# A CIN kernel on one core: another order of loads and first instructions in its opening

### What does this kernel compute?

```python
def _cin_forward(x, ws, bs):
    b, m, D = x.shape
    prev = x
    logit = []
    for k in range(len(ws)):
        h = prev.shape[1]
        z = jnp.einsum('bmd,bhd->bdmh', x, prev).reshape(b, D, m * h)
        t = jnp.einsum('bdc,co->bdo', z, ws[k]) + bs[k]
        t = jnp.transpose(t, (0, 2, 1))
        norm = jnp.sqrt(jnp.sum(t * t, axis=(-2, -1), keepdims=True))
        t = t / norm
        logit.append(t)
        prev = t
    return jnp.sum(jnp.concatenate(logit, axis=1), axis=-1)
```

### Which lines change?

SyncE issues the x rows of tile 0 first. Layer 0's weights, the biases and the identity are issued by ScalarE, which then takes one square root of a column of ones (into a new tile, spare) and counts w0_queued up; SyncE waits for this before it issues layer 1's weights. Layer 2's weights are issued behind the x rows of tile 1, which wait for acc0 of tile 0. TensorE runs 24 matmuls of ones on ones into acc12 before it waits for the weights of layer 0.

```diff
--- before.py
+++ after.py
@@ -25,6 +25,7 @@
 ADDS = GROUPS - 2
 PRODUCT_SLOTS = 8
 Z0_FIRST = 4
+WARM_UPS = 24
 
 
 TURN_AT = 5
@@ -85,6 +86,7 @@
         wl = sb("wl", [128, 2, FIELDS, UNITS], f32r)
         bias = sb("bias", [128, 3])
         ones = sb("ones", [128, 128])
+        spare = sb("spare", [128, 1])
         ssq = sb("ssq", [128, TB])
         usum = [None, sb("usum1", [128, TB]), sb("usum2", [128, TB])]
         rroot = sb("rroot", [128, TB])
@@ -104,6 +106,7 @@
         x0_loaded = sem("x0_loaded")
         xrow_loaded = [sem("xrow_loaded0"), sem("xrow_loaded1")]
         w0_loaded = sem("w0_loaded")
+        w0_queued = sem("w0_queued")
         ws_loaded = [[sem(f"ws_loaded{k}_{n}") for n in range(len(PARTS))] for k in (1, 2)]
         bias_loaded = sem("bias_loaded")
         identity_loaded = sem("identity_loaded")
@@ -181,31 +184,18 @@
                 sp.dma_start(bass.AP(out.tensor, (i + layer * TILES) * (128 * TB), [[TB, 128], [1, TB]]),
                              outb[:, layer, :]).then_inc(out_stored[layer], 16)
 
-            k3 = PER_K * (K0 - 1)
-            sp.dma_start(w0s[0:PER_K * FIELDS, 0:K0 - 1, :],
-                         w0a[0:k3].rearrange("(j r) h o -> (r h) j o", r=PER_K)).then_inc(w0_loaded, 16)
-            sp.dma_start(w0s[0:LAST_K0, K0 - 1, :], w0a[k3:].rearrange("r h o -> (r h) o")).then_inc(w0_loaded, 16)
-            sp.wait_ge(w0t_zeroed, 1)
-            sp.dma_start(w0t[0:PER_K * FIELDS, 1:K0 - 1, :],
-                         w0b[PER_K:k3].rearrange("(j r) h o -> (r h) j o", r=PER_K)).then_inc(w0_loaded, 16)
-            sp.dma_start(w0t[0:LAST_K0, K0 - 1, :], w0b[k3:].rearrange("r h o -> (r h) o")).then_inc(w0_loaded, 16)
-            sp.dma_start(w0t[FIELDS:PER_K * FIELDS, 0, :],
-                         w0b[1:PER_K].rearrange("r h o -> (r h) o")).then_inc(w0_loaded, 16)
-            load_x0(0)
-            for k, b in enumerate((b0, b1, b2)):
-                sp.dma_start(bias[:, k:k + 1], b.rearrange("(o a) -> o a", a=1)).then_inc(bias_loaded, 16)
-
             def load_weights(k, w):
                 for n, (a, b) in enumerate(PARTS):
                     sp.dma_start(ws[:, k, a:b, :], w[:, a:b, :]).then_inc(ws_loaded[k][n], 16)
 
+            load_x0(0)
+            sp.wait_ge(w0_queued, 1)
             load_weights(0, w1)
             load_xrow(0)
-            sp.dma_start(identity[:], eye).then_inc(identity_loaded, 16)
+            sp.wait_ge(acc0_ready, 1)
+            load_x0(1)
             load_weights(1, w2)
             load_xrow(1)
-            sp.wait_ge(acc0_ready, 1)
-            load_x0(1)
             store(0, 0)
 
             for i in range(TILES):
@@ -339,6 +329,23 @@
                 a, b = PARTS[n]
                 nc.scalar.activation(wh[:, k, a:b, :], ws[:, k, a:b, :], ACT.Copy).then_inc(wh_ready, 1)
 
+            k3 = PER_K * (K0 - 1)
+            nc.scalar.dma_start(w0s[0:PER_K * FIELDS, 0:K0 - 1, :],
+                                w0a[0:k3].rearrange("(j r) h o -> (r h) j o", r=PER_K)).then_inc(w0_loaded, 16)
+            nc.scalar.dma_start(w0s[0:LAST_K0, K0 - 1, :],
+                                w0a[k3:].rearrange("r h o -> (r h) o")).then_inc(w0_loaded, 16)
+            act.wait_ge(w0t_zeroed, 1)
+            nc.scalar.dma_start(w0t[0:PER_K * FIELDS, 1:K0 - 1, :],
+                                w0b[PER_K:k3].rearrange("(j r) h o -> (r h) j o", r=PER_K)).then_inc(w0_loaded, 16)
+            nc.scalar.dma_start(w0t[0:LAST_K0, K0 - 1, :],
+                                w0b[k3:].rearrange("r h o -> (r h) o")).then_inc(w0_loaded, 16)
+            nc.scalar.dma_start(w0t[FIELDS:PER_K * FIELDS, 0, :],
+                                w0b[1:PER_K].rearrange("r h o -> (r h) o")).then_inc(w0_loaded, 16)
+            for k, b in enumerate((b0, b1, b2)):
+                nc.scalar.dma_start(bias[:, k:k + 1], b.rearrange("(o a) -> o a", a=1)).then_inc(bias_loaded, 16)
+            nc.scalar.dma_start(identity[:], eye).then_inc(identity_loaded, 16)
+            act.wait_ge(ones_set, 1)
+            nc.scalar.activation(spare[:], ones[:, 0:1], ACT.Sqrt).then_inc(w0_queued, 1)
             act.wait_ge(bias_loaded, 48)
             for n in range(len(PARTS)):
                 round_weights(0, n)
@@ -609,6 +616,8 @@
                     nc.tensor.matmul(to, pl[k][:, rows], high, start=False, stop=True).then_inc(inner_ready[e], 1)
 
             pe.wait_ge(ones_set, 1)
+            for n in range(WARM_UPS):
+                nc.tensor.matmul(acc12[:, 0:128], ones[:], ones[:], start=True, stop=True)
             pe.wait_ge(w0_summed, 2)
             for j in range(K0):
                 layer0(0, j)
```

### What does the profiler show before the change?

The page is one execution under the profiler, slowest core; times in us unless marked ns, Lnnn a source line. Parts: engine busy times, 40 slices in busy tenths (PEclk is TensorE's granted clock), DMA queues, the critical chain, the costliest instruction groups (busy, mean ns, idle before and its releaser), DMA issues. The chain is left out here.

```text
span 2041.0 us, 35234 instructions
## 1 busy us (share of the span) xinstructions
PE 1981.2 (97%) x8576; PEld 1558.3 (76%) x8576; DVE 1779.1 (87%) x6001; ACT 1562.2 (77%) x5388; POOL 1721.6 (84%) x1441
## 2 busy tenths in 40 slices
PE   3999999999999999999999999999999999999997
PEld 2777777777777777777777777777777777777776
DVE  4988988889888889888898888898888998888998
ACT  3777777777777777777777777787777777777776
POOL 1989888898888888888888888888888988888876
PEclk9999999999999999999999999999999999999999
DMA  7100111101111101111011111011110111110100
GB/s 192 37 20 23 39 40 40 37 5 39 39 40 37 24 19 40 39 40 37 5 38 39 40 37 28 15 40 39 40 37 10 33 39 40 38 33 10 40 2 2
DMA packets 52288, 71.13 MB, mean 35 GB/s; under 512 B 16353, under 2 KB 22098, under 8 KB 52082
## 3 DMA queue, kind: packets, MB, share of 16 engines
q1 hardware_dynamic: 52082, 68.89, 14.2%
HBM read 67.30 MB, written 1.57 MB: 34 GB/s over the span
## 5 line engine op out<-in xcount | busy, mean ns | idle before, releaser
L332 ACT ACTIVATE products<-inner,xrow 128x128 f32<-128x128 f32 x4992 | 1422.9, 375 | 411.0 <-PE inner L609 389.0
L488 DVE SCALAR_TENSOR_TENSOR part<-inner,xrow,part 128x128 f32<-128x128 f32 x4608 | 1302.0, 339 | 177.5 <-PE inner L609 167.0
L607 PE MATMUL inner<-wh,ph 128*128 128x512 f32 (+1 forms) x2560 | 1099.4, 429 | 21.3 <-DVE part L488 15.4
L245 POOL TENSOR_TENSOR wide<-wide,products 128x512 f32<-128x512 f32 (+1 forms) x768 | 947.4, 1250 | 112.6 <-ACT products L332 104.9
L608 PE MATMUL inner<-wl,ph 128*128 128x512 f32 (+1 forms) x2560 | 989.8, 387 | 0.0
L609 PE MATMUL inner<-wh,pl 128*128 128x512 f32 (+1 forms) x2560 | 989.0, 386 | 0.0
L607 PEld LDWEIGHTS inner<-wh,ph 128*128 128x128 f32 x2560 | 481.4, 188 | 173.9 <-DVE part L488 72.3
L608 PEld LDWEIGHTS inner<-wl,ph 128*128 128x128 f32 x2560 | 482.4, 188 | 127.5 <-issue 52.2
L609 PEld LDWEIGHTS inner<-wh,pl 128*128 128x128 f32 x2560 | 480.8, 188 | 93.5
L245 POOL TENSOR_TENSOR wide<-products 128x512 f32<-128x512 f32 x256 | 328.3, 1299 | 146.5 <-ACT products L332 144.2
L232 POOL TENSOR_TENSOR x<-x,xa 117x512 f32<-117x512 f32 (+1 forms) x220 | 282.8, 1305 | 41.2 <-DMA x<-x 41.2
(11 more groups left out here) (33 smaller groups left out, 531.8 us busy)
## 6 DMA issues: line engine op xcount, KB each, us to landing
x<-x SPq DMA_DIRECT2D x64, 546.0 KB
x<-x SPq DMA_DIRECT2D x32, 468.0 KB
xa<-x SPq DMA_DIRECT2D x32, 234.0 KB
ws<-w SPq DMA_DIRECT2D x8, 512.0 KB, 15.1
xrow<-xr SPq DMA_DIRECT2D x32, 78.0 KB, 1.8
out<-outb SPq DMA_DIRECT2D x96, 16.0 KB, 1.4
ws<-w SPq DMA_DIRECT2D x2, 448.0 KB, 14.7
w0s<-w0a SPq DMA_DIRECT2D x1, 351.0 KB
```

The lines of the kernel that those rows point to most:

```text
L245: nc.gpsimd.tensor_tensor(sum_, before, products[:, (pair * GROUPS + g) % PRODUCT_SLOTS, cols], ALU.add).then_inc(adds, 1)
L332: ins = nc.scalar.activation(products[:, num % PRODUCT_SLOTS, cols], inner[POOL][num % ACT_SLOTS][:, cols], ACT.Copy, scale=xrow[i % 2][:, ...
L488: ins = nc.vector.scalar_tensor_tensor(to, source, scalar, sum_, ALU.mult, ALU.add)
L607: nc.tensor.matmul(to, ph[k][:, rows], high, start=True, stop=False)
```

### What were the times without the change?

| | |
|---|---|
| median of 3 runs | 2043.25 us (2042.4 to 2043.42) |
| profiled execution's own time | 2042.84 us |
| its span in the profile | 2041.0 us |
| mean granted clock of TensorE | 0.996 |
| TensorE (PE) busy | 1981.2 us, 97% |
| VectorE (DVE) busy | 1779.1 us, 87% |
| GpSimd (POOL) busy | 1721.6 us, 84% |
| ScalarE (ACT) busy | 1562.2 us, 77% |

### What happened to the run time?

| | before | after |
|---|---|---|
| median of 10 runs | 2043.08 us (2042.31 to 2044.19) | 2047.76 us (2046.72 to 2050.03) |
| profiled execution's own time | 2042.84 us | 2048.15 us |
| its span | 2041.0 us | 2046.4 us |
| mean granted clock | 0.996 | 0.990 |

What follows compares the result with a forecast made beforehand. TensorE, busy for 97% of the span beyond the first 60 us, was taken as the bound, so only the opening counts: 2043.25 - 2.2 (earlier x) + 1.7 (grown stall), about 2042.7 us, range 2038.5 to 2047.0.

Steps and rivals of the forecast that it cites:

- the sum's second term: TensorE's turn 4 pause before tile 1: its stall for the second x load and layer 2's weights grows, adding 1.7 us.
- The first term: Opening of tile 0: x issued 2.3 us earlier lands near 19.5 instead of 21.69 us, gaining 2.2 us.
- The second x load keeps its 16.1 us with the weights queued behind it: Tile 1's x load: comes 2.2 us earlier with acc0, layer 2's weights queued behind it; 16.1 us seen with nothing beside.
- When ScalarE goes on: Turn 2: ScalarE wants layer 2's weights at 41.1 us, gets them near 46.3, stands about 5 us; TensorE reaches turn 4 near 48.6.
- The clock behind the pause: Clock fall, priced only before layer 0 because the ones matmuls end early; part of the slower case of about 2049 us.
- The steady state: Beyond the first 60 us nothing changes; TensorE is busy for 97% of the span there.
- The dropped table load: Opening, ScalarE: the second table load, 1.28 us at 31.91, lies beside VectorE's remainders ending at 32.9; counted as nothing.
- The 24 ones matmuls at the start: Opening, TensorE: they end long before x lands; counted as nothing.
- the strongest way to slower: Queues share, layer 2's 2.5 MB (about 7 us) delays second x, clock falls before layer 0: about 2049 us; slower 0.16.

### Why was the prediction wrong?

The main cause of the loss is that layer 2's weights (and with them the 78 KB of xrow rows of tile 1) were issued behind the x rows of tile 1 instead of well ahead of them. With that part alone added to the old kernel it took 2049.74 us against 2042.79 us; with that part alone taken out of the changed kernel it took 2042.17 us against the 2047.76 us of the full change.

I forecast 2042.7 us, no change, and the time was 2047.76 us, outside my range. The step that failed is the sum's second term, the 1.7 us for the grown pause of TensorE in turn 4. Measured from the first inner matmul to the third of VectorE's reductions of merged sums, where the difference has settled, it was 6.3 us (65.65 us instead of 59.38 us). The wait for layer 2's weights was named; that the second x load would itself be slower, and that TensorE would come out of the pause at half clock, was not in the sum. The first term failed too, in the same direction: 2.2 us of gain were forecast and 1.0 us was measured. Together they give the 5.3 us by which the profiled kernel was longer (6.3 - 1.0).

The term did not follow from its own places either. I had TensorE reach turn 4 at 48.6 us with 0.7 us of matmuls still to do, so layer 0 of the next tile at 49.3 us; moved forward by the gain of 2.2 us alone it would stand at 46.5 us (48.67 - 2.2). That is 2.8 us and not 1.7 us, and with it the sum would have been about 2043.9 us.

- **The gain of issuing x first.** I said x would land near 19.5 us and 2.2 us would be gained. It was used at 20.67 us and 1.0 us was gained in the profiled execution. From issue to use x took 19.9 us beside layer 0's weights, against 18.6 us behind them. Issued 2.3 us earlier, it gave 1.3 us of that back, which I put down to the transfers beside it; no run isolates it. The gain of 1.0 us is that of one pair of traces: in the six traces with x issued first the first inner matmul starts at 36.85 to 38.11 us, in the two with the old opening at 37.87 and 38.48 us. Layer 0's weights moved from 5.99 to 18.76 us. They were not late, but close to being so. In the end, with the order of the later loads restored, all of this was worth 0.6 us against the kernel before, inside the measurement's interval.
- **The second x load keeps its 16.1 us with the weights queued behind it.** This was the wrong assumption behind the second term. x took 18.6 us in the changed kernel and 18.4 to 18.7 us in the four other traces with the weights behind it, and 15.9, 16.1 and 16.7 us in the three without. So it took 1.7 to 2.9 us longer with these weights, and the xrow rows of tile 1, issued behind it in the same queue. The old trace already had a row of that kind: its first x load, with 2.5 MB of layer 1's weights issued behind it from 7.60 us on, took 18.6 us. I read that time as the price of standing behind layer 0's weights. The Trainium skill, "DMA: Bandwidth & Descriptors", Queues, rings and completion order, says that each DMA engine takes the descriptors of one ring in order, and that a transfer's completion count waits for all earlier writes of that engine. By its first half alone, x would have landed as without the weights; the traces do not bear that reading out, and no run here shows which part of the path was shared, nor what the weights in another queue would do.
- **When ScalarE goes on.** I put the first part of layer 2's weights at 46.3 us, about 1.1 us behind an x at 45.1 us (47.27 - 2.2). It came at 49.78 us, 0.8 us behind x at 48.98 us. The gap between the two was nearly right, but the weights were 3.5 us late and x 3.9 us: 2.5 us from the slower load, 1.4 us from an issue at 30.37 us instead of 29.0 us. ScalarE had had these weights at once before and now stood 7.14 us for them. TensorE went on at 51.81 us, where I had 48.6 us, and its pause was 6.95 us instead of 2.32 us.
- **The clock behind the pause.** I priced it only as a rival and only before layer 0. It fell in the long pause, and TensorE ran at 0.51 of its speed from 51.5 to 57.5 us; before, the pause of 2.32 us left it at 1.00. With 30 more ones matmuls in the pause the granted clock stayed at 1.00, and the way from the first inner matmul to the third reduction shortened by 1.2 us of the 6.3 us that it had grown. These ones matmuls themselves held TensorE up by about 1.0 us at the end of the pause, so my estimate for the half clock is up to about 2.2 us. The median moved by only 0.6 us (2047.19 us), which the runs do not resolve.
- **The two waits do not add.** I held ScalarE's wait for the cause of the pause and x for its neighbour. When the roundings were moved to turns 8 to 16 the kernel no longer waited for the weights on ScalarE, and it still took 2047.82 us; with the same late roundings and the old order of loads it took 2042.94 us. So with the late roundings the order of the loads is enough for 4.9 us without any wait of ScalarE, and x, which took 18.7 us instead of 16.7 us, is the only load that TensorE's work is seen to wait for there (3.64 us). It is 2.0 us more until TensorE reaches layer 0 of the next tile, and then 5.65 us of TensorE at half clock (50.95 to 56.6 us, no pause in them), which by count is up to 2.8 us; this share was not isolated by a run of its own, and at least 0.5 us of the 5.3 us by which these two traces differ at the third reduction stays unassigned. What ScalarE's wait would cost with an undelayed x was not tried.
- **What was right.** The steady state carried the difference unchanged, though it settled by 103 us and not by the 60 us that I had set: 5.25 us at the third reduction (97.25 us of the old trace), 5.31 us at the last. The dropped table load lay beside VectorE's remainders (31.91 to 33.19 us, the remainders to 32.95 us), and I counted nothing for it; no run took it out alone, but the whole of the new opening, with the old order of the later loads, gave no more than the unresolved 0.6 us. The Trainium skill, "ScalarE: Activation LUTs", What ACT_TABLE_LOAD costs, gives about 1.28 us for the load itself, and the trace has 1.28 us. The 24 ones matmuls at the start gave nothing that the runs resolve: without them the changed kernel took 2048.23 us. The rival that I called the strongest way to slower, queues that share and a clock that falls, ended near the truth, but in part by luck: it had layer 2's weights cost about 7 us of queue and the second x came 2.5 us later, and the clock that fell to some effect was that of the later pause. I had given slower only 0.16.

The ledger of the profiled executions, in TensorE's time: 1.0 us gained up to the first inner matmul. From there to layer 0 of the next tile 16.40 us instead of 10.80 us, 5.6 us lost: 4.6 us of it are the longer pause (6.95 - 2.32), the other 1.0 us came with the last matmuls of the turn, which now stood behind the pause and ran at half clock (1.44 us, 51.81 to 53.25 us). Another 0.7 us were lost up to the third reduction. The sum is 5.3 us.

### What carries over to other kernels?

Moving a load "behind" a more urgent one does not make the urgent one immune: here it took 18.6 us instead of 16.1 us. Ask when the moved load's first reader wants it, and price the urgent load at the duration that a trace shows with the same volume behind it. A load that is issued long before its reader and keeps nobody waiting is best left there: layer 2's weights, issued from 15.20 us and wanted at 43.31 us, were such a load. Where the late load makes TensorE wait longer than before, look at the granted clock of the windows behind the wait, since the price may not end with it; a slow stretch ahead of a wait can cost nothing (5.3 us at 0.50 ahead of the wait for x, with layer 2's weights issued early again, and 59.39 us to the third reduction against 59.38 us).

### What did the runs show of the hardware that was not expected?

- The x load of 1.8 MB took 16.1 us without the weights behind it and 18.6 us with 2.5 MB issued behind it in the same queue, and this held over three traces without the weights behind it (15.9 to 16.7 us) and five with them (18.4 to 18.7 us). The first x load took 18.6 us behind 0.76 MB and 19.9 us beside them in another queue; in both kernels layer 1's 2.5 MB were issued behind it, from 7.6 us on.
- The granted clock in the rows is 1.00 at the start of every trace, also where TensorE works at the lower level. Layer 0's matmuls of the kernel before, first those in 24.5 to 26.0 us and then those in 27.5 to 28.5 us (count, duration in ns as minimum, median and maximum), under a granted clock of 1.00 throughout:

```profile
L559 PE MATMUL acc<-x,w0s x3: 1061/1061/1061, 23.5 to 25.2; 117*128 117x512 f32 x3
```

```profile
L559 PE MATMUL acc<-x,w0s x4: 592/618/754, 26.9 to 28.4; 117*128 117x512 f32 x4
```

  The same form takes 1061 ns and later 592 ns. The changed kernel has the same 1061 ns there, under a granted clock of 0.50. So the two kernels' first matmuls of layer 0 run alike, with and without the ones matmuls ahead of them, and the 1.00 at the start of a trace is not evidence of a full clock.
- The ones matmuls themselves show the step under a constant 1.00 in the clock's column (window, length, PE busy, clock, DMA share, GB/s, of TensorE alone):

```profile
4.00:5.00 1.00, 1.00 (x7) 1.00 0.60 182
5.00:6.00 1.00, 1.00 (x6) 1.00 0.92 219
6.00:7.00 1.00, 1.00 (x10) 1.00 0.85 166
7.00:8.00 1.00, 1.00 (x11) 1.00 0.96 241
```

  7 and 6 of them start in the two windows before 6 us and 10 and 11 in the two behind it. They were over at 9.1 us, and by 10 to 15 us the mean granted clock was 0.81 and by 15 to 20 us 0.50, before x was there.
